# Delta-rule block steps: each vector instruction split over two halves of the value columns and interleaved

## The chip, the cores and the metric

The kernel runs on one core of one Trainium2 chip. The metric is device time in microseconds (us), median of several runs. TensorE (PE), VectorE (DVE), ScalarE (ACT), GpSimd (POOL) and SyncE (SP) each run their own instruction stream and are ordered by semaphores alone.

## The reference, cut to what matters

The program is a four-layer network on 32 x 256 tokens of 128 features, in float32. The change touches the attention of the third layer, a delta rule over 256 steps for each of 32 sequences and 16 heads. Keys and values of a head have 8 elements, so the state `Sm` of a head is an 8 x 8 matrix:

```python
def step(Sm, inp):
    qi, ki, vi, bi = inp
    Sk = jnp.einsum('bhkv,bhk->bhv', Sm, ki)
    upd = ki[..., :, None] * (vi - Sk)[..., None, :]
    Sm = Sm + bi[..., None, None] * upd
    oi = jnp.einsum('bhkv,bhk->bhv', Sm, qi)
    return (Sm, oi)
S0 = jnp.zeros((B, Hh, dk, dv), q.dtype)
_, out = jax.lax.scan(step, S0, (qt, kt, vt, bt))
```

A step needs the state that the step before it has left. The eight value columns (index v) of a state do not mix: each column is its own recurrence.

## The kernel before, in words

The 32 sequences are cut into four parts of 8. In a part, 16 heads x 8 sequences fill the 128 partitions, so one vector instruction advances 128 states at once. Class `DeltaRule` holds a part's recurrence. `prepare` (four pieces) rewrites the inputs so that two steps can be taken together; `block` (L1539) takes one such pair of steps, and there are `BLOCKS` = 128 of them in a part.

A block is four VectorE instructions, each of which waits on a semaphore that the one before it raises. They are called P, R, O and S here:

- **P** (L1544) multiplies the state `terms[:, 0]` (8 value columns x 8 key elements) with four vectors from `mq`, into a slot of `ring`: 256 products a partition. It waits for `state_ready`.
- **R** (L1549) sums 9 elements for each of 32 results (8 products and a ninth element, placed there by ScalarE) into `ur`: 288 elements read, 32 written. It waits for `products_ready` and for `placed`.
- **O** (L1554) forms the outer product of the two steps' errors in `ur` with their keys in `kk`, into `terms[:, 1:3]`: 128 elements. It waits for `errors_ready`.
- **S** (L1556) sums the old state and the two outer products into the other state buffer: 192 elements read, 64 written. It waits for `outer_ready`; the next block's P waits for it.

Blocks are handed out in groups of four (`GROUP`), one group in each slot of another stage, and four slots go to `prepare` first. So a part has 32 slots with four blocks each. The recurrence of parts 0 to 2 is laid into the experts' stage `l1f_experts` of the next part (stages 1 to 3, traced as `l1e`; stage 0 has none), that of part 3 into the first call of `l2_output` (`l2o`).

In `l1f_experts` a slot is one of 36 pairs of a token chunk and an expert. VectorE takes the slot's four blocks (`rule.advance`), then one instruction that weights the expert's output into `wy` (L1678, or L1681 for the ninth expert); in three of the 36 slots it also splits the next chunk in two (L205, L1662). GpSimd waits for `wy` and adds it to `x` (L1633, 128 x 512, both operands in SBUF). ScalarE runs four Gelu instructions (L1644) and a copy (L1650), then `place` (L1576), which copies the ninth elements of a later group into the ring and waits on `errors_ready` for the blocks that had that part of the ring before. TensorE's experts follow.

In `l2_output` a slot is a piece of a chain per pair of token chunks: VectorE does a group of blocks, then two instructions that TensorE waits for (L1968, L1973, L1978, or L1987 for each of four quarters of the feed-forward), with L1990 and L1994 at the end of a pair. No GpSimd instruction of 512 elements runs there, only a small power (L1940, 128 x 4).

SP loads a part's inputs at the stage's start (`load`) and stores its outputs once `errors_ready` has counted all blocks (`store`).

Of the kernel before, what the change touches and what calls it, by code (L numbers as in the profile page):

```python
# [17 lines left out]
ALU = mybir.AluOpType  # L18
AX = mybir.AxisListType
# [506 lines left out]
def bcast(ap, axis, n):  # L526

    a = ap.unsqueeze(axis)
    shape = list(a.shape)
    shape[axis] = n  # L530
    return a.to_broadcast(shape)
# [895 lines left out]
class DeltaRule:  # L1427
# [5 lines left out]
    H, HD, BG = 16, 8, 8  # L1433
# [45 lines left out]
            sp.dma_start(self.ur[:, self.HD + d, :], self.by_dim("q", d)).then_inc(self.q_loaded, 16)  # L1479

    def store(self, sp):
        sp.wait_ge(self.errors_ready, self.BLOCKS)
        for d in range(self.HD):
            sp.dma_start(self.by_dim("o", d), self.ur[:, self.HD + d, :]).then_inc(self.stored, 16)
        sp.wait_ge(self.stored, self.HD * 16)

    def prepare(self, dve, step):
        nc, HD, B = self.nc, self.HD, self.BLOCKS
        if step == 0:
            self.ch = Chain(dve, self.pre_step, 0, 0)  # L1490
        ch = self.ch
        kk, m, q, u = self.kk[:, :, :], self.mq[:, :, :, 0], self.ur[:, HD:2 * HD, :], self.ur[:, 0:HD, :]
        moved, r = self.mq[:, :, :, 1], q
        pair = lambda a: a.rearrange("p d (n j) -> p d n j", j=2)
        first, second = (lambda a: pair(a)[:, :, :, 0]), (lambda a: pair(a)[:, :, :, 1])
        narrow = self.tmp.rearrange("p (d n) -> p d n", n=B)
        wide = self.tmp.rearrange("p (d t) -> p d t", t=S)
        halves = (slice(0, HD // 2), slice(HD // 2, HD))
        beta2 = self.beta.rearrange("p (n j) -> p n j", j=2)[:, :, 1]
        own = self.half[0]  # L1500

        def then(op):
            ch.wait(ch.mark(op))

        if step == 0:
            nc.vector.memset(self.terms[:, 0, 0, :, :], 0.0).then_inc(self.state_ready, 1)
            dve.wait_ge(self.beta_loaded, 16)
            dve.wait_ge(self.k_loaded, HD * 16)
            then(nc.vector.tensor_tensor(narrow, first(kk), second(kk), ALU.mult))
            then(nc.vector.tensor_reduce(self.gram, narrow.rearrange("p d n -> p n d"), AX.X, ALU.add))  # L1510
            then(nc.vector.tensor_tensor(self.gram, self.gram, beta2, ALU.mult))
            ch.mark(nc.vector.scalar_tensor_tensor(m, kk, -1.0, bcast(self.beta, 1, HD), ALU.mult, ALU.mult))
            dve.wait_ge(self.v_loaded, HD * 16)
            then(nc.vector.tensor_tensor(u, u, bcast(self.beta, 1, HD), ALU.mult))
        elif step == 1:
            dve.wait_ge(self.q_loaded, HD * 16)
            then(nc.vector.tensor_tensor(narrow, first(kk), second(q), ALU.mult))
            then(nc.vector.tensor_reduce(self.cross, narrow.rearrange("p d n -> p n d"), AX.X, ALU.add))
            for n, half in enumerate(halves):
                then(nc.vector.tensor_tensor(wide, kk[:, half, :], q[:, half, :], ALU.mult))  # L1520
                then(nc.vector.tensor_reduce(self.half[n], wide.rearrange("p d t -> p t d"), AX.X, ALU.add))
            then(nc.vector.tensor_tensor(own, own, self.half[1], ALU.add))
        elif step == 2:
            then(nc.vector.tensor_tensor(narrow, first(m), bcast(self.gram, 1, HD), ALU.mult))
            then(nc.vector.tensor_tensor(second(m), second(m), narrow, ALU.subtract))
            then(nc.vector.tensor_tensor(narrow, first(u), bcast(self.gram, 1, HD), ALU.mult))
            then(nc.vector.tensor_tensor(second(u), second(u), narrow, ALU.subtract))
            for half in halves:
                then(nc.vector.tensor_tensor(wide, m[:, half, :], bcast(own, 1, HD // 2), ALU.mult))
                then(nc.vector.tensor_tensor(moved[:, half, :], q[:, half, :], wide, ALU.add))  # L1530
        else:
            then(nc.vector.tensor_tensor(narrow, first(m), bcast(self.cross, 1, HD), ALU.mult))
            then(nc.vector.tensor_tensor(second(moved), second(moved), narrow, ALU.add))
            then(nc.vector.tensor_tensor(r, u, bcast(own, 1, HD), ALU.mult))
            then(nc.vector.tensor_tensor(narrow, first(u), bcast(self.cross, 1, HD), ALU.mult))
            nc.vector.tensor_tensor(second(r), second(r), narrow, ALU.add).then_inc(self.pre_ready, 1)
            dve.wait_ge(self.pre_ready, 1)

    def block(self, dve, b):  # L1539
        nc, HD = self.nc, self.HD  # L1540
        t, slot, cur = slice(2 * b, 2 * b + 2), b % self.RING, b % 2
        terms, prod = self.terms[:, cur, :, :, :], self.ring[:, 2 * slot:2 * slot + 2, :, :]
        dve.wait_ge(self.state_ready, b + 1)
        nc.vector.tensor_tensor(prod.rearrange("p t (a v) k -> p (t a) v k", a=2)[:, :, :, 0:HD], bcast(terms[:, 0, :, :], 1, 4),  # L1544
                                bcast(self.mq[:, :, t, :].rearrange("p d t a -> p (t a) d"), 2, HD),
                                ALU.mult).then_inc(self.products_ready, 1)
        dve.wait_ge(self.products_ready, b + 1)
        dve.wait_ge(self.placed, b // self.GROUP + 1)
        nc.vector.tensor_reduce(self.ur[:, :, t].rearrange("p v t -> p t v"), prod, AX.X,  # L1549
                                ALU.add).then_inc(self.errors_ready, 1)  # L1550
        dve.wait_ge(self.errors_ready, b + 1)
        errors = bcast(self.ur[:, 0:HD, t].rearrange("p v t -> p t v"), 3, HD)
        keys = bcast(self.kk[:, :, t].rearrange("p d t -> p t d"), 2, HD)
        nc.vector.tensor_tensor(terms[:, 1:3, :, :], errors, keys, ALU.mult).then_inc(self.outer_ready, 1)  # L1554
        dve.wait_ge(self.outer_ready, b + 1)
        nc.vector.tensor_reduce(self.terms[:, 1 - cur, 0, :, :].rearrange("p v k -> p (v k)"),  # L1556
                                terms.rearrange("p s v k -> p (v k) s"), AX.X, ALU.add).then_inc(self.state_ready, 1)

    def advance(self, dve, slot):
        if slot < self.PRE:  # L1560
# [5 lines left out]
    def place(self, act, slot):  # L1566
        g = slot + 1 - self.PRE
        if not 0 <= g < self.GROUPS:
            return
        if g < 2:  # L1570
            act.wait_ge(self.pre_ready, 1)
        else:
            act.wait_ge(self.errors_ready, (g - 1) * self.GROUP)
        n = 2 * self.GROUP
        at = g % 2 * n
        self.nc.scalar.activation(self.ring[:, at:at + n, :, self.HD],  # L1576
                                  self.ur[:, :, g * n:(g + 1) * n].rearrange("p v t -> p t v"),
                                  ACT.Copy).then_inc(self.placed, 1)
# [1310 lines left out]
```

## Time and profile before

| what | value |
|---|---|
| time before, median of 3 runs | 6375.72 us (6374.42 to 6385.59) |
| the profiled execution's own time | 6386.19 us |
| its span, first to last instruction | 6384.3 us |
| TensorE matmul busy | 5277.5 us, 83% |
| VectorE busy | 3823.3 us, 60%, 7223 instructions |
| ScalarE busy | 2375.6 us, 37% |
| GpSimd busy | 1017.1 us, 16% |
| HBM traffic over the span | 9 GB/s |

Shares over the whole span average stages with different limits, so the stages that hold the change are read by themselves. "Busy" of a matmul is modelled from pipelined records. The start of a row and its duration are in us in the timeline, with two decimals; the mean in a grouped row is in ns. Two rows of one engine may overlap by a little: the next instruction is already started while the last results of the one before are written.

### The profile page before, as it was taken

What the parts mean: (1) busy time and instruction counts of PE and PEld (TensorE: products, weight loads), DVE (VectorE), ACT (ScalarE), POOL (GpSimd) and SP (SyncE); (2) the same over time, 40 slices, a digit from 0 to 9 for tenths busy, and PEclk for the clock granted to TensorE, in tenths of its full rate; (3) what the DMA queues carried; (4) which work ended last, traced back from release to release, by engine and by line L of the source; (5) the groups of instructions that cost most, each with busy time, mean ns of one, the idle gap of its engine ahead of it and who ended that gap; (6) DMA issues with size and microseconds to landing.
All of it is one profiled execution on the core that took longest, in us unless ns stands there. A gap on an engine that the chain in (4) does not pass through costs nothing. (4 is left out here: it accounts for less than half of the span.)

```text
span 6384.3 us, 68881 instructions
## 1 busy us (share of the span) xinstructions
PE 5277.5 (83%) x22652; PEld 3029.6 (47%) x22652; DVE 3823.3 (60%) x7223; ACT 2375.6 (37%) x4011; POOL 1017.1 (16%) x1443
## 2 busy tenths in 40 slices
PE   7989898887888888498887877855578999997998
PEld 3444444453444444365554545432234555554554
DVE  5555555564554544512996978968854454445666
ACT  4656555513444444053332333321123444442221
POOL 2222222203122222111111111110002000000000
PEclk9989898978999998598897988967788999998999
DMA  1000000000000000000001001010000000000000
GB/s 47 1 1 1 1 1 1 2 0 4 0 0 0 0 0 30 0 2 22 20 1 48 1 14 34 1 60 7 7 15 10 0 0 0 0 0 11 0 0 27
DMA packets 31088, 58.44 MB, mean 9 GB/s; under 512 B 4017, under 2 KB 21297, under 8 KB 30001
## 3 DMA queue, kind: packets, MB, share of 16 engines
q1 hardware_dynamic: 30896, 56.12, 2.6%
q8 instruction: 92, 1.51, 0.1%
q14 instruction: 100, 0.81, 0.0%
HBM read 34.61 MB, written 21.50 MB: 9 GB/s over the span
## 5 line engine op out<-in xcount | busy, mean ns | idle before, releaser
L1715 PE MATMUL l1e_ps<-l1e_hg,l1f_w 128*128 128x512 f32 x1152 | 524.0, 598 | 8.0 <-ACT l1e_hg L1644 8.0
L211 PE MATMUL l1e_ps<-l1e_n_high,l1f_w_high 128*128 128x512 f32 x576 | 268.3, 466 | 216.8 <-ACT l1e_hg L1644 164.5
L1633 POOL TENSOR_TENSOR x<-x,l1e_wy 128x512 f32<-128x512 f32 x144 | 229.4, 1593 | 1276.6 <-DVE l1e_wy L1678 1172.7
L1644 ACT ACTIVATE l1e_hg<-l1e_ps,l1f_w 128x512 f32<-128x512 f32 x576 | 364.8, 685 | 31.0 <-PE l1e_ps L213 25.6
L1715 PEld LDWEIGHTS l1e_ps<-l1e_hg,l1f_w 128*128 128x128 f32 x1152 | 222.3, 193 | 234.3 <-issue 221.3
L517 POOL TENSOR_TENSOR l0a_ga<-l0a_ga,l0a_y 128x512 f32<-128x512 f32 x128 | 168.8, 1318 | 799.3 <-ACT l0a_ga L430 661.1
L2463 PE MATMUL l3a_ps<-l3a_qe,l3a_key 128*128 128x512 f32 x512 | 264.8, 599 | 16.5 <-ACT l3a_negT L2287 16.5
L979 DVE TENSOR_REDUCE l1a_mx<-l1a_ps 128x2 f32<-128x512 f32 (+1 forms) x384 | 232.4, 680 | 72.5 <-PE l1a_ps L1083 72.5
L360 PE MATMUL l0a_ps<-l0a_y,l0a_w 128*128 128x512 f32 x512 | 240.0, 614 | 18.1 <-ACT l0a_h L426 15.2
L212 PE MATMUL l1e_ps<-l1e_n_rest,l1f_w_high 128*128 128x512 f32 x576 | 251.2, 436 | 0.0
L213 PE MATMUL l1e_ps<-l1e_n_high,l1f_w_rest 128*128 128x512 f32 x576 | 250.8, 435 | 0.0
L211 PEld LDWEIGHTS l1e_ps<-l1e_n_high,l1f_w_high 128*128 128x128 f32 x576 | 122.0, 212 | 267.7 <-ACT l1e_hg L1644 167.8
L1576 ACT ACTIVATE l1e_rec_ring<-l1e_rec_ur 128x128 f32<-128x128 f32 x96 | 42.2, 440 | 544.5 <-DVE l1e_rec_ur L1549 480.7
L1544 DVE TENSOR_TENSOR l1e_rec_ring<-l1e_rec_terms,l1e_rec_mq 128x256 f32<-128x256 f32 x384 | 232.2, 605 | 9.9
L2290 ACT ACTIVATE l3a_probs<-l3a_ps 128x512 f32<-128x512 f32 x256 | 153.0, 598 | 207.9 <-PE l3a_ps L2466 207.9
L2442 PE MATMUL l3a_ps<-l3a_key,l3a_qe 128*128 128x256 f32 x1024 | 228.0, 381 | 0.7 <-ACT l3a_qe L2280 0.7
L367 PE MATMUL l0a_ps<-l0a_h,l0a_w 128*128 128x512 f32 x512 | 224.9, 592 | 0.0
L914 ACT ACTIVATE l1a_probs<-l1a_ps 128x512 f32<-128x512 f32 x384 | 193.2, 631 | 63.6 <-PE l1a_ps L1114 63.6
L486 DVE RECIPROCAL l0a_junk<-l0a_den 128x512 f32<-128x512 f32 x64 | 214.6, 3353 | 2.2
L2442 PEld LDWEIGHTS l3a_ps<-l3a_key,l3a_qe 128*128 128x128 f32 x1024 | 193.2, 190 | 35.2 <-issue 7.2
L1678 DVE SCALAR_TENSOR_TENSOR l1e_wy<-l1e_ps,l1f_w,l1e_gs 128x512 f32<-128x512 f32 x128 | 95.4, 745 | 189.1 <-PE l1e_ps L1715 188.7
L1554 DVE TENSOR_TENSOR l1e_rec_terms<-l1e_rec_ur,l1e_rec_k 128x128 f32<-128x128 f32 x384 | 197.4, 514 | 13.3
(532 smaller groups left out, 11747.8 us busy)
## 6 DMA issues: line engine op xcount, KB each, us to landing
x<-in_x SPq DMA_DIRECT2D x1, 4096.0 KB, 12.1
l2a_v_scratch<-l2p_v SPq DMA_DIRECT2D x16, 256.0 KB, 2.4
l2a_q_scratch<-l2p_q SPq DMA_DIRECT2D x16, 256.0 KB, 3.7
l2a_k_scratch<-l2p_k SPq DMA_DIRECT2D x16, 256.0 KB, 4.3
l2o_o<-l2a_o_scratch SPq DMA_DIRECT2D x16, 256.0 KB, 3.2
out_xt<-x SPq DMA_DIRECT2D x1, 4096.0 KB, 11.1
l0a_w<-in_l_attention SPq DMA_DIRECT2D x1, 3098.0 KB, 10.2
l1e_rec_k<-l2a_k_scratch SPq DMA_DIRECT2D x24, 128.0 KB, 2.3
```

The source lines that it names most:

```text
L211: nc.tensor.matmul(out, lh, rh, start=start, stop=False)
L212: nc.tensor.matmul(out, lh, rr, start=False, stop=False)
L213: return nc.tensor.matmul(out, lr, rh, start=False, stop=stop)
L360: nc.tensor.matmul(bank[s][j % 2][:, :], wt("w1", i, j * P, P), y[s][:, :], start=True, stop=True).then_inc(h_ready, 1)
L367: mm = nc.tensor.matmul(bank[s][0][:, :], wt("w2", i, j * P, P), h[s][:, j, :], start=j == 0, stop=j == HT - 1)
L979: nc.vector.tensor_reduce(mx[:, b * 2 + qt, h0:h0 + (g - 1) * J + 1:J], bank[n % RING][:, :].rearrange("p (g c) -> p g c", g=g), AX.X, ALU ...
L1544: nc.vector.tensor_tensor(prod.rearrange("p t (a v) k -> p (t a) v k", a=2)[:, :, :, 0:HD], bcast(terms[:, 0, :, :], 1, 4), bcast(self.mq[ ...
L1633: nc.gpsimd.tensor_tensor(xs, xs, wy[:, n % 2, :], ALU.add).then_inc(summed, 1)
L1644: nc.scalar.activation(hg[:, n % 2, j, :], bank[j][:, :], ACT.Gelu_apprx_tanh, bias=b1[:, e, j:j + 1]).then_inc(hg_ready, 1)
L1715: mm = nc.tensor.matmul(bank[4 + n % 2][:, :], w2[:, e, j, :], hg[:, n % 2, j, :], start=j == 0, stop=j == FT - 1)
L2442: mm = nc.tensor.matmul(bank[u % RING][:, i * S:(i + 1) * S], qe[:, 2 * hp + i, t * P:(t + 1) * P], key[:, b * S:(b + 1) * S], start=True, ...
L2463: nc.tensor.matmul(bank[u % RING][:, :], key[:, t * P:(t + 1) * P], qe[:, 2 * hp:2 * hp + 2, b * S:(b + 1) * S], start=True, stop=False)
```

## The change

Each of the four instructions of a block becomes two, one for value columns 0 to 3 and one for 4 to 7. They are issued as P0 P1 R0 R1 O0 O1 S0 S1, each waiting for the instruction of its own half alone. Every semaphore of the block counts twice as far, and so do the counts that ScalarE's `place` and SP's `store` wait for.

```diff
     def store(self, sp):
-        sp.wait_ge(self.errors_ready, self.BLOCKS)
+        sp.wait_ge(self.errors_ready, 2 * self.BLOCKS)
...
-            nc.vector.memset(self.terms[:, 0, 0, :, :], 0.0).then_inc(self.state_ready, 1)
+            nc.vector.memset(self.terms[:, 0, 0, :, :], 0.0).then_inc(self.state_ready, 2)
...
-        dve.wait_ge(self.state_ready, b + 1)
-        nc.vector.tensor_tensor(prod.rearrange("p t (a v) k -> p (t a) v k", a=2)[:, :, :, 0:HD], bcast(terms[:, 0, :, :], 1, 4),
-                                bcast(self.mq[:, :, t, :].rearrange("p d t a -> p (t a) d"), 2, HD),
-                                ALU.mult).then_inc(self.products_ready, 1)
-        dve.wait_ge(self.products_ready, b + 1)
+        by_vector = prod.rearrange("p t (a v) k -> p (t a) v k", a=2)
+        by_kind = prod.rearrange("p t (a v) k -> p t a v k", a=2)
+        values = self.ur[:, :, t].rearrange("p (a v) t -> p t a v", a=2)
+        keys = self.kk[:, :, t].rearrange("p d t -> p t d")
+        halves = (slice(0, HD // 2), slice(HD // 2, HD))
+        for n, half in enumerate(halves):
+            dve.wait_ge(self.state_ready, 2 * b + n + 1)
+            nc.vector.tensor_tensor(by_vector[:, :, half, 0:HD], bcast(terms[:, 0, half, :], 1, 4),
+                                    bcast(self.mq[:, :, t, :].rearrange("p d t a -> p (t a) d"), 2, HD // 2),
+                                    ALU.mult).then_inc(self.products_ready, 1)
         dve.wait_ge(self.placed, b // self.GROUP + 1)
-        nc.vector.tensor_reduce(self.ur[:, :, t].rearrange("p v t -> p t v"), prod, AX.X,
-                                ALU.add).then_inc(self.errors_ready, 1)
-        dve.wait_ge(self.errors_ready, b + 1)
-        errors = bcast(self.ur[:, 0:HD, t].rearrange("p v t -> p t v"), 3, HD)
-        keys = bcast(self.kk[:, :, t].rearrange("p d t -> p t d"), 2, HD)
-        nc.vector.tensor_tensor(terms[:, 1:3, :, :], errors, keys, ALU.mult).then_inc(self.outer_ready, 1)
-        dve.wait_ge(self.outer_ready, b + 1)
-        nc.vector.tensor_reduce(self.terms[:, 1 - cur, 0, :, :].rearrange("p v k -> p (v k)"),
-                                terms.rearrange("p s v k -> p (v k) s"), AX.X, ALU.add).then_inc(self.state_ready, 1)
+        for n, half in enumerate(halves):
+            dve.wait_ge(self.products_ready, 2 * b + n + 1)
+            nc.vector.tensor_reduce(values[:, :, :, half], by_kind[:, :, :, half, :], AX.X,
+                                    ALU.add).then_inc(self.errors_ready, 1)
+        for n, half in enumerate(halves):
+            dve.wait_ge(self.errors_ready, 2 * b + n + 1)
+            nc.vector.tensor_tensor(terms[:, 1:3, half, :], bcast(values[:, :, 0, half], 3, HD),
+                                    bcast(keys, 2, HD // 2), ALU.mult).then_inc(self.outer_ready, 1)
+        for n, half in enumerate(halves):
+            dve.wait_ge(self.outer_ready, 2 * b + n + 1)
+            nc.vector.tensor_reduce(self.terms[:, 1 - cur, 0, half, :], terms[:, :, half, :].rearrange("p s v k -> p v k s"),
+                                    AX.X, ALU.add).then_inc(self.state_ready, 1)
...
-            act.wait_ge(self.errors_ready, (g - 1) * self.GROUP)
+            act.wait_ge(self.errors_ready, 2 * (g - 1) * self.GROUP)
```

## Rows read from the trace of the kernel before

**Rows 1.** Stretch, length, busy PE, PEld, DVE, ACT, POOL: experts' stage 1, output stage.

```profile
3030.00:3377.00 347.00, 270.56 (x852) 165.36 (x853) 315.48 (x584) 116.53 (x210) 61.43 (x38) 0.89 0.04 13
...
4270.00:4680.00 410.00, 211.65 (x456) 98.70 (x456) 327.27 (x646) 47.39 (x92) 16.40 (x12) 0.73 0.07 21
```

**Rows 2.** VectorE by line, stage 1's slots with blocks: busy us, mean ns, idle before.

```profile
L1544 DVE TENSOR_TENSOR l1e_rec_ring<-l1e_rec_terms,l1e_rec_mq 128x256 f32<-128x256 f32 x128 | 77.4, 605 | 3.3
L1554 DVE TENSOR_TENSOR l1e_rec_terms<-l1e_rec_ur,l1e_rec_k 128x128 f32<-128x128 f32 x128 | 65.7, 513 | 4.4
L1549 DVE TENSOR_REDUCE l1e_rec_ur<-l1e_rec_ring 128x32 f32<-128x288 f32 x128 | 58.2, 455 | 4.4
L1556 DVE TENSOR_REDUCE l1e_rec_terms<-l1e_rec_terms 128x64 f32<-128x192 f32 x127 | 47.4, 374 | 4.4
L1678 DVE SCALAR_TENSOR_TENSOR l1e_wy<-l1e_ps,l1f_w,l1e_gs 128x512 f32<-128x512 f32 x29 | 21.5, 743 | 0.0
```

**Rows 3.** The same view, output stage's slots with blocks.

```profile
L1544 DVE TENSOR_TENSOR l2o_rec_ring<-l2o_rec_terms,l2o_rec_mq 128x256 f32<-128x256 f32 x128 | 76.3, 596 | 3.3
L1549 DVE TENSOR_REDUCE l2o_rec_ur<-l2o_rec_ring 128x32 f32<-128x288 f32 x128 | 58.2, 455 | 7.1 <-ACT l2o_rec_ring L1576 2.9
L1554 DVE TENSOR_TENSOR l2o_rec_terms<-l2o_rec_ur,l2o_rec_k 128x128 f32<-128x128 f32 x128 | 49.2, 385 | 4.4
L1556 DVE TENSOR_REDUCE l2o_rec_terms<-l2o_rec_terms 128x64 f32<-128x192 f32 x127 | 47.4, 373 | 4.4
L1987 DVE TENSOR_TENSOR l2o_sg<-l2o_sg,l2o_ps 128x512 f32<-128x512 f32 x43 | 28.0, 681 | 22.2 <-PE l2o_ps L2030 22.2
```

**Rows 4.** Timeline, VectorE and GpSimd around one slot of stage 1: start, duration.

```profile
3252.38 0.75 DVE L1678 SCALAR_TENSOR_TENSOR l1e_wy<-l1e_ps,l1f_w,l1e_gs 128x512 f32<-128x512 f32 x1
...
3261.25 0.74 DVE L1678 SCALAR_TENSOR_TENSOR l1e_wy<-l1e_ps,l1f_w,l1e_gs 128x512 f32<-128x512 f32 x1
3261.91 0.62 DVE L1544 TENSOR_TENSOR l1e_rec_ring<-l1e_rec_terms,l1e_rec_mq 128x256 f32<-128x256 f32 x1
3262.07 1.62 POOL L1633 TENSOR_TENSOR x<-x,l1e_wy 128x512 f32<-128x512 f32 x1 [7.25 <-DVE l1e_wy L1678]
3262.56 0.46 DVE L1549 TENSOR_REDUCE l1e_rec_ur<-l1e_rec_ring 128x32 f32<-128x288 f32 x1
3263.05 0.89 DVE L1554 TENSOR_TENSOR l1e_rec_terms<-l1e_rec_ur,l1e_rec_k 128x128 f32<-128x128 f32 x1
```

**Rows 5.** VectorE by line, contiguous operands at two sizes, whole span.

```profile
L193 DVE TENSOR_TENSOR l2p_newton<-l2p_rms 128x128 f32<-128x128 f32 x48 | 14.0, 293 | 1.6
L1520 DVE TENSOR_TENSOR l1e_rec_ring<-l1e_rec_k,l1e_rec_ur 128x1024 f32<-128x1024 f32 x6 | 7.4, 1226 | 0.2
L544 DVE TENSOR_REDUCE l0f_rank<-l0f_gt 128x32 f32<-128x256 f32 x16 | 6.7, 420 | 0.6
L544 DVE TENSOR_REDUCE l3f_rank<-l3f_gt 128x64 f32<-128x1024 f32 x16 | 19.5, 1220 | 0.5
```

**Rows 6.** Twelve reductions in a row without a wait: grouped row, then timeline.

```profile
L979 DVE TENSOR_REDUCE l1a_mx<-l1a_ps 128x2 f32<-128x512 f32 x256 | 155.9, 680 | 72.5 <-PE l1a_ps L1083 72.5
...
2090.70 7.26 DVE L979 TENSOR_REDUCE l1a_mx<-l1a_ps 128x2 f32<-128x512 f32 x12
```

**Rows 7.** Timeline, output stage: two short instructions between an S and its P.

```profile
4374.73 0.37 DVE L1556 TENSOR_REDUCE l2o_rec_terms<-l2o_rec_terms 128x64 f32<-128x192 f32 x1
4375.02 0.22 DVE L1973 TENSOR_SCALAR l2o_mseps<-l2o_ps 128x4 f32<-128x4 f32 x2
4375.16 0.58 DVE L1544 TENSOR_TENSOR l2o_rec_ring<-l2o_rec_terms,l2o_rec_mq 128x256 f32<-128x256 f32 x1
```

**Rows 8.** Timeline, first layer: two independent VectorE instructions (first alone, then both), GpSimd.

```profile
81.36 0.48 DVE L489 SCALAR_TENSOR_TENSOR l0a_vv<-l0a_qq,l0a_kv,l0a_junk 128x256 f32<-128x256 f32 x1
...
81.36 1.89 DVE L489 SCALAR_TENSOR_TENSOR l0a_vv<-l0a_qq,l0a_kv,l0a_junk 128x256 f32<-128x256 f32 x2
...
81.47 1.49 POOL L517 TENSOR_TENSOR l0a_ga<-l0a_ga,l0a_y 128x512 f32<-128x512 f32 x1 [0.26 <-ACT l0a_ga L419]
```

## The prediction

> **What bounds the kernel now.** I read the busy time by stretch first, because shares over the whole span mix stages with different limits. In an experts' stage that carries the recurrence VectorE is busy 315 of 347 us, in the output stage 327 of 410 us; no other engine comes near it in the second, and TensorE has 271 us in the first [rows 1]. Next come VectorE's groups by line. In stage 1 the instruction that needs TensorE's result (L1678) never waited: 0.0 us idle over 29 of them, and P, R, O and S have 3 to 4 us of idle each in 128 blocks [rows 2]. So in its 32 slots with blocks VectorE is the bound, and what a slot costs is read from VectorE alone. In the output stage VectorE waits for TensorE 22 us before L1987, 22 of 410, and by the code the first of a pair's four has no group ahead of it; so there too most of a block's time is on the path [rows 1, 3]. The timeline of one slot then shows the order, and who stands in whose way: 8.87 us from one L1678 to the next (3252.38 to 3261.25) [rows 4].
>
> **What the parts of a slot cost.** Two things are to be seen in these rows besides durations. First, a dependent instruction starts after the end of the one before it: the idle before R, O and S is 4.4 us in 128, that is 34 ns each [rows 2]. An independent one starts before that end: twelve reductions of 680 ns took 7.26 us, so each of the 11 steps saved (12 x 0.680 - 7.26) / 11 = 82 ns [rows 6]. Second, in every slot GpSimd's addition (L1633) and VectorE's two-input products get in each other's way. In the slot shown GpSimd starts at 3262.07 while P runs to 3262.53, ends at 3263.69, 1.16 us after P, and O, begun at 3263.05, ends 0.25 us after GpSimd, at 0.89 us in place of 0.39 [rows 4]. R between them ran its usual 0.46. O's mean of 513 ns fits one such O of four: (4 x 513 - 890) / 3 = 387 ns for the others, so GpSimd costs a slot 0.50 us now [rows 2, 4].
>
> The sum for a slot before: 4 x (605 + 455 + 387 + 374) = 7284, L1678 743, the stop 503, 15 dependent steps x 34 = 510, less 2 independent ones x 82 = 164: 8876 ns, against 8.87 us read off [rows 2, 4, 6].
>
> **What a half costs.** The trace has no half instruction; I take the duration as a fixed part plus a part that goes with the elements. Contiguous products cost 293 ns for 128 elements and 1226 for 1024, so 1.04 a element and 160 fixed; reductions 420 for 256 and 1220 for 1024, so 153 fixed [rows 5]. The strided operands of P and O raise the part by element (P: (605 - 160) / 256 = 1.74 ns), and that is halved with the elements. The bounds for P are 303 (no fixed part) and 605 (nothing but); the rows of the same two operations at two sizes exclude both ends, and I take their fixed part. What they leave open is whether strides also raise it: 10 ns more on P and O would make each of their halves 5 longer, 10 us over 2048 of them, and that is kept for the range. Halves: P 382, R 304, O 274, S 264, sum 1224 in place of 1821; in the output stage 378, 304, 272, 263, sum 1217 in place of 1809 [rows 2, 3, 5].
>
> **Whether the hand-over is hidden.** In the new order a consumer comes two instructions after its producer. Each instruction holds the engine for its duration less 82 ns. S0 ends 264 ns after its start, P0 of the next block is due 2 x (264 - 82) = 364 after it: 100 ns to spare where a dependent step needs 34. For the others the spare is 110 (O to S) to 218 (P to R). The row nearest to this is in the output stage: S ends at 4375.10, two short instructions follow, and P, which waits for that S, starts at 4375.16, 0.06 us after S and still 0.08 before the end of the second short one [rows 7]. With 0.06 all of the step was hidden, so I take it as hidden with 100, and the 32 block instructions of a slot and L1678 make 33 steps of -82.
>
> **What GpSimd costs then.** P0 and P1 are both two-input products, back to back. GpSimd asks while P0 runs, as now. The nearest row is a pair of independent two-input products in the first layer: the first runs from 81.36 to 81.84, GpSimd comes at 81.47 and ends at 82.96, and the second, due at about 81.76, ends only at 83.25: GpSimd got in between them [rows 8]. So I let it in between P0 and P1. It ends 1.16 us after P0, P1 0.25 later, 1.41 after P0 where it would have ended 382 - 82 = 0.30 after: the stop is 1.11 us instead of 0.50. It was partly covered by R before, and R0 now stands behind P1. The bounds: 0.66, if VectorE keeps the port (worked out below), and 1.62, if P1 stood for the whole of GpSimd's row [rows 4]; the upper would add 49 us, but 0.46 of that row is GpSimd's own wait for P, so I take 1.11.
>
> **The sum.** A slot after: 8 x 1224 = 9792, L1678 743, the stop 1110, less 33 x 82 = 2706: 8939 ns, 63 more than before; 96 such slots in three stages: +6.0 us. The blocks alone gain 0.55 us a slot, GpSimd takes 0.61 back. Output stage, a group of four: before 4 x 1809 + 15 x 34 = 7746, after 8 x 1217 - 31 x 82 = 7194: -552 ns, 32 groups: -17.7 us. Together -12 us (rounded).
>
> Costed at nothing: the waits of ScalarE's copy and of SP's stores on doubled counts. Both wait for R1 of a block, which has O0, O1, S0, S1 behind it as R had O and S; behind ScalarE's wait stand the Gelus, which VectorE did not miss (0.0 idle before L1678) [rows 2]. Their cover gone, each place would cost VectorE what R's idle shows now in the output stage, 2.9 us over the part [rows 3]. The wait for `placed` still stands right ahead of the sums; behind it are R0 and R1 and all that follows, as R was. The memset and the DMAs are as they were.
>
> The profiled execution took 6386.2 us, 10.5 over the median of 6375.7. So the profile would go to 6374, the median to **6364 us**. About 0.2% (12.8 us) is what a measurement of this kernel can tell from no change; the forecast lies just inside it.
>
> **The rivals.**
> *Hand-over exposed (slower).* The price is up to 34 + 82 = 116 ns at each of 96 x 33 + 32 x 31 = 4160 steps, 483 us in all, so 6847 us at the worst; 2.8 ns a step take the 12 us away, and 6 ns a step make it slower by over 0.2%. It would act where the spare time is smallest, at S to P and O to S. For it: the spare is only some 100 ns, and no row shows eight such waits in a row. Against it: the 0.06 us that sufficed [rows 7]. I give it 17 in 100, mostly at 6 to 30 ns a step (6364 and 25 to 125: 6389 to 6489). By the Trainium skill, page "VectorE: DVE Perf Modes", section "The DRAIN you can't avoid", the next instruction does not start until the pipe is empty, semaphore or not, so that the count of instructions is what costs; by that the time would be the worst one above, and 3 of the 17 stand for it. Rows 6, where steps without a wait start 82 ns early, speak against that.
>
> *VectorE keeps the port over both halves (faster).* P1 runs on, GpSimd ends 1.16 us after P1, and O0, 64 elements, ends 0.14 later: 1.60 us after P0 instead of 0.94, a stop of 0.66. That saves 0.45 us in 96 slots, 43 us: 6321. Rows 8 speak against it; but GpSimd came there on another pair of instructions. 10 in 100.
>
> *The output stage's gain is not seen at the end.* TensorE's chain, idle before L1987 for 22 us already [rows 3], ends last instead: only +6 is left, 6382. Against it: those 22 us of 410 leave VectorE last nearly everywhere else [rows 1, 3]. 11 in 100. That the change doesn't split what it says can be left out: the diff halves every operand of the block.
>
> **How the numbers follow.** My own case has 62 in 100, and 10 us for P's and O's fixed part, 1 ns on every half (4 us) and 0.05 us on the stop (5 us) make it 6344 to 6384: 26 faster by over 0.2%, 30 within, 6 slower. With the rivals: faster 26 + 10 = 0.36, within 30 + 11 = 0.41, slower 6 + 17 = 0.23. The range takes in the port's case below and the small end of the exposed hand-over above: 6320 to 6392.
>
> **What would show it.** Right: eight groups of 128 a stage at 382, 304, 274, 264 ns with no idle before them; of each four P1 one at 1.49 us and O0 never stopped; slots of 8.94 us; groups of 7.2 us in the output stage, which is some 17 us shorter. Idle before R0, O0, S0 or P0 shows the hand-over exposed; O0 stopped and P1 not shows the port kept; more idle before L1987 shows the third. The forecast is wrong if halves cost more than half plus the fixed part, which the mean by line would tell at once.

## The result, and the profile after

The changed kernel takes 6293.47 us, median of 3 runs (6284.88 to 6297.88), against 6375.72 before: a ratio of 0.9864 with a 95% interval of 0.9842 to 0.9887. That is 82 us faster, where 12 were forecast, and below the range of 6320 to 6392. The profiled execution took 6293.47 us itself, its span 6291.7.

First the length of the stages. From the first P of a part to SP's first store of its outputs, right behind the last R, the windows view shows for experts' stage 1 before (columns as in [rows 1]):

```profile
3081.00:3366.90 285.90, 234.84 (x736) 142.75 (x736) 269.31 (x549) 101.13 (x187) 51.55 (x32) 0.92 0.00 1
```

and for the same stretch after, and the output stage's:

```profile
3075.00:3341.40 266.40, 221.57 (x736) 133.14 (x736) 266.30 (x1059) 101.01 (x187) 52.90 (x32) 0.97 0.00 1
```

```profile
4262.80:4578.40 315.60, 180.87 (x398) 84.52 (x397) 269.28 (x1114) 42.50 (x84) 12.03 (x10) 0.77 0.03 7
```

A stage is 19.5 us shorter, three of them 58; the output stage's stretch, 338.4 us before (4334.3 to 4672.7), is 22.8 us shorter. Together that is 81 us, near the 82 of the medians, so the gain is in the 96 and 32 slots that were changed. The two profiled spans differ by more, 92.6 us, as the execution profiled before lay 10.5 us above its median; 6 of the other 11 us lie ahead of the first block. VectorE's idle time in stage 1 is gone: it is 269.3 busy of 285.9 us before, 266.3 of 266.4 after. It does the same elements in twice as many instructions and no longer pauses between them.

VectorE's groups by line in that stage after, against [rows 2]:

```profile
L1550 DVE TENSOR_TENSOR l1e_rec_ring<-l1e_rec_terms,l1e_rec_mq 128x128 f32<-128x128 f32 x256 | 89.4, 389 | 0.0
L1560 DVE TENSOR_TENSOR l1e_rec_terms<-l1e_rec_ur,l1e_rec_k 128x64 f32<-128x64 f32 x255 | 76.0, 337 | 0.0
L1556 DVE TENSOR_REDUCE l1e_rec_ur<-l1e_rec_ring 128x16 f32<-128x144 f32 x256 | 64.7, 293 | 0.0
L1564 DVE TENSOR_REDUCE l1e_rec_terms<-l1e_rec_terms 128x32 f32<-128x96 f32 x254 | 53.6, 251 | 0.0
L1686 DVE SCALAR_TENSOR_TENSOR l1e_wy<-l1e_ps,l1f_w,l1e_gs 128x512 f32<-128x512 f32 x29 | 21.5, 741 | 0.0
```

No idle time stands before any of them: each hand-over is hidden. R and S are some 11 and 13 ns shorter than the forecast's 304 and 264. P's mean is near its 382 and O's far above its 274, because stops are in them; the view of one line (shortest, median, longest) parts them:

```profile
L1550 DVE TENSOR_TENSOR l1e_rec_ring<-l1e_rec_terms,l1e_rec_mq x768: 350/372/1512, 3075.0 to 4122.9; 128x128 f32<-128x128 f32 x192
```

```profile
L1560 DVE TENSOR_TENSOR l1e_rec_terms<-l1e_rec_ur,l1e_rec_k x768: 244/263/1005, 3077.1 to 4123.8; 128x64 f32<-128x64 f32 x192
```

The timeline shows who is stopped where, against [rows 4]; a row x2 holds both halves. "The port" is, as in the prediction, the name for what GpSimd's addition and VectorE's two-input products take in turn (R, which reads one tensor, ran its usual 0.46 us beside the addition [rows 4]):

```profile
3225.70 0.74 DVE L1686 SCALAR_TENSOR_TENSOR l1e_wy<-l1e_ps,l1f_w,l1e_gs 128x512 f32<-128x512 f32 x1
3226.36 0.68 DVE L1550 TENSOR_TENSOR l1e_rec_ring<-l1e_rec_terms,l1e_rec_mq 128x128 f32<-128x128 f32 x2
3226.52 1.69 POOL L1641 TENSOR_TENSOR x<-x,l1e_wy 128x512 f32<-128x512 f32 x1 [6.52 <-DVE l1e_wy L1686]
3226.95 0.51 DVE L1556 TENSOR_REDUCE l1e_rec_ur<-l1e_rec_ring 128x16 f32<-128x144 f32 x2
3227.38 1.14 DVE L1560 TENSOR_TENSOR l1e_rec_terms<-l1e_rec_ur,l1e_rec_k 128x64 f32<-128x64 f32 x2
3228.44 0.43 DVE L1564 TENSOR_REDUCE l1e_rec_terms<-l1e_rec_terms 128x32 f32<-128x96 f32 x2
3228.78 0.67 DVE L1550 TENSOR_TENSOR l1e_rec_ring<-l1e_rec_terms,l1e_rec_mq 128x128 f32<-128x128 f32 x2
...
3230.48 0.66 DVE L1550 TENSOR_TENSOR l1e_rec_ring<-l1e_rec_terms,l1e_rec_mq 128x128 f32<-128x128 f32 x2
...
3234.94 0.74 DVE L1686 SCALAR_TENSOR_TENSOR l1e_wy<-l1e_ps,l1f_w,l1e_gs 128x512 f32<-128x512 f32 x1
3235.60 1.81 DVE L1550 TENSOR_TENSOR l1e_rec_ring<-l1e_rec_terms,l1e_rec_mq 128x128 f32<-128x128 f32 x2
3235.77 1.40 POOL L1641 TENSOR_TENSOR x<-x,l1e_wy 128x512 f32<-128x512 f32 x1 [7.56 <-DVE l1e_wy L1686]
3237.34 0.50 DVE L1556 TENSOR_REDUCE l1e_rec_ur<-l1e_rec_ring 128x16 f32<-128x144 f32 x2
```

In the first slot both P halves run through (0.68 us), GpSimd's row is 1.69 us long (1.26 at its shortest) and O0 is stopped (1.14 for the pair, where the later pairs take 0.44 to 0.45). So it is in 84 of the 96 slots: the rival "VectorE keeps the port over both halves", O0 stopped by 0.70 us. In the other 12 GpSimd gets in between P0 and P1, as forecast: the pair takes 1.81, P1 alone 1.50 of it, against 1.49 forecast. These are the first two slots of each stage and those just behind a split of the next chunk. A block without a stop takes 1.70 us (3228.78 to 3230.48); the forecast had 2 x (382 + 304 + 274 + 264 - 4 x 82) = 1792 ns. Before, a block took 1961 ns: the steps from the start of one instruction to the start of the next were 638, 489, 426 and 408 (medians, as all steps here).

In the output stage, against [rows 3]:

```profile
L1556 DVE TENSOR_REDUCE l2o_rec_ur<-l2o_rec_ring 128x16 f32<-128x144 f32 x256 | 65.7, 301 | 2.7 <-ACT l2o_rec_ring L1584 2.2 <-DVE l2o_rec_ring L1550 0.5
L1995 DVE TENSOR_TENSOR l2o_sg<-l2o_sg,l2o_ps 128x512 f32<-128x512 f32 x43 | 28.1, 688 | 21.7 <-PE l2o_ps L2038 21.7
L1998 DVE TENSOR_TENSOR l2o_h<-l2o_h,l2o_ps 128x512 f32<-128x512 f32 x10 | 6.9, 688 | 21.9 <-PE l2o_ps L2043 21.9
```

ScalarE's copy costs R0 2.2 us in all, 2.9 before. The wait for TensorE ahead of `l2o_sg` did not grow (21.7, L1987 before 22.2 [rows 3]), but that ahead of `l2o_h` did, from 16.8 us before (the line is L1990 there):

```profile
L1990 DVE TENSOR_TENSOR l2o_h<-l2o_h,l2o_ps 128x512 f32<-128x512 f32 x10 | 6.9, 686 | 16.8 <-PE l2o_ps L2035 16.8
```

### The profile page after: what moved, and what is told of

Read it like the earlier page. It is cut to its first block and busy times, and to the rows that moved or that the text cites. A ratio compares the mean times of both kernels' runs of the same rounds, so it can differ in the third digit from the quotient of the medians.

```text
span 6291.7 us, 70881 instructions
## 1 busy us (share of the span) xinstructions
PE 5197.4 (83%) x22604; PEld 2982.9 (47%) x22652; DVE 3802.5 (60%) x9271; ACT 2373.7 (38%) x4011; POOL 1020.2 (16%) x1443
## 5 line engine op out<-in xcount | busy, mean ns | idle before, releaser
L211 PE MATMUL l1e_ps<-l1e_n_high,l1f_w_high 128*128 128x512 f32 x576 | 252.5, 438 | 204.4 <-ACT l1e_hg L1652 152.4
L1723 PEld LDWEIGHTS l1e_ps<-l1e_hg,l1f_w 128*128 128x128 f32 x1152 | 219.7, 191 | 234.8 <-issue 222.6
L1550 DVE TENSOR_TENSOR l1e_rec_ring<-l1e_rec_terms,l1e_rec_mq 128x128 f32<-128x128 f32 x768 | 268.9, 391 | 0.0
L212 PE MATMUL l1e_ps<-l1e_n_rest,l1f_w_high 128*128 128x512 f32 x576 | 234.8, 408 | 0.0
L213 PE MATMUL l1e_ps<-l1e_n_high,l1f_w_rest 128*128 128x512 f32 x576 | 233.8, 406 | 0.0
L1560 DVE TENSOR_TENSOR l1e_rec_terms<-l1e_rec_ur,l1e_rec_k 128x64 f32<-128x64 f32 x768 | 229.5, 339 | 0.0
L1686 DVE SCALAR_TENSOR_TENSOR l1e_wy<-l1e_ps,l1f_w,l1e_gs 128x512 f32<-128x512 f32 x128 | 95.3, 745 | 189.3 <-PE l1e_ps L1723 188.8
```

Source lines behind the costliest of these rows:

```text
L211: nc.tensor.matmul(out, lh, rh, start=start, stop=False)
L212: nc.tensor.matmul(out, lh, rr, start=False, stop=False)
L213: return nc.tensor.matmul(out, lr, rh, start=False, stop=stop)
L1550: nc.vector.tensor_tensor(by_vector[:, :, half, 0:HD], bcast(terms[:, 0, half, :], 1, 4), bcast(self.mq[:, :, t, :].rearrange("p d t a -> ...
L1560: nc.vector.tensor_tensor(terms[:, 1:3, half, :], bcast(values[:, :, 0, half], 3, HD), bcast(keys, 2, HD // 2), ALU.mult).then_inc(self.ou ...
L1723: mm = nc.tensor.matmul(bank[4 + n % 2][:, :], w2[:, e, j, :], hg[:, n % 2, j, :], start=j == 0, stop=j == FT - 1)
```

## The experiments

Four questions were left: what the split costs and what laying the chains into each other brings; why the halves hold the engine for less than forecast; what GpSimd takes back; and who gets the port between two products. All kernels start from the changed one unless said otherwise. Where no interval is given, a time is that of a single run; seven runs of the kernel before spread over 12 us (6372.69 to 6384.67). The first four ran beside a run of the kernel before of 6372.06 us.

**One half after the other.** The same eight instructions and waits, in the order P0 R0 O0 S0 P1 R1 O1 S1 (the edit in short):

```diff
+        for n, half in enumerate(halves):
+            (P of this half)
+            (R of this half)
+            (O of this half)
+            (S of this half)
```

> The eight half instructions of a block in the order P0 R0 O0 S0 P1 R1 O1 S1: split, but not laid into each other, so that nearly every step is dependent again. Theory A (an instruction that starts while the one before it is finishing is recorded about 10 ns shorter; a half that starts after a wait costs the fixed part of 160 or 153 ns plus half of the rest): means of 382, 304, 274 (where GpSimd doesn't stop it) and 264 ns, some 34 ns between them. Theory B (the fixed part of these strided forms is near 140 ns wherever they stand): 372, 296, 264, 254 ns, as in the changed kernel. By A a block is 8 x (306 + 34) = 2720 ns against 1951 before, and the kernel takes about 6376 + 512 x 0.77 = 6770 us; by B 2650 ns and about 6735 us. If the split by itself brought the gain, it would stay near 6293.

It took 6695.05 us. VectorE's groups by line, stage 1:

```profile
L1550 DVE TENSOR_TENSOR l1e_rec_ring<-l1e_rec_terms,l1e_rec_mq 128x128 f32<-128x128 f32 x254 | 94.2, 371 | 0.0
L1559 DVE TENSOR_TENSOR l1e_rec_terms<-l1e_rec_ur,l1e_rec_k 128x64 f32<-128x64 f32 x254 | 86.5, 340 | 8.8
L1556 DVE TENSOR_REDUCE l1e_rec_ur<-l1e_rec_ring 128x16 f32<-128x144 f32 x254 | 77.4, 305 | 17.8 <-DVE l1e_rec_ring L1550 0.5
L1562 DVE TENSOR_REDUCE l1e_rec_terms<-l1e_rec_terms 128x32 f32<-128x96 f32 x254 | 66.9, 263 | 8.7
```

The timeline from an S1 on, over the next block's first half to the R1 behind it:

```profile
3101.02 0.26 DVE L1562 TENSOR_REDUCE l1e_rec_terms<-l1e_rec_terms 128x32 f32<-128x96 f32 x1
3101.20 0.37 DVE L1550 TENSOR_TENSOR l1e_rec_ring<-l1e_rec_terms,l1e_rec_mq 128x128 f32<-128x128 f32 x1
3101.68 0.30 DVE L1556 TENSOR_REDUCE l1e_rec_ur<-l1e_rec_ring 128x16 f32<-128x144 f32 x1
3102.01 0.27 DVE L1559 TENSOR_TENSOR l1e_rec_terms<-l1e_rec_ur,l1e_rec_k 128x64 f32<-128x64 f32 x1
3102.32 0.26 DVE L1562 TENSOR_REDUCE l1e_rec_terms<-l1e_rec_terms 128x32 f32<-128x96 f32 x1
3102.50 0.37 DVE L1550 TENSOR_TENSOR l1e_rec_ring<-l1e_rec_terms,l1e_rec_mq 128x128 f32<-128x128 f32 x1
3102.90 0.30 DVE L1556 TENSOR_REDUCE l1e_rec_ur<-l1e_rec_ring 128x16 f32<-128x144 f32 x1
```

Halves that wait last as long as forecast: R 305 (304), O 272 in the median (274), S 264 (264). Interleaved, the same instructions are recorded at 294, 263 and 251. So the size of these halves was right, and what was wrong is what an instruction in a row of overlapped ones takes. P starts without a wait in both orders, so its 382 is not shown. The time expected was 75 us too high mainly because in this order P of the other half never waits for the S ahead of it (it starts 0.18 us after that S does), which the sum had overlooked. In this order the split costs 6695 - 6372 = 323 us. Of this, 35 us are the late start of R0: 103 ns behind P0's end, where R1 starts 34 behind P1's, so (103 - 34) x 512 blocks. The order of the instructions, nothing else, gives back 6695 - 6293 = 402.

By the Trainium skill, page "VectorE: DVE Perf Modes", section "The DRAIN you can't avoid", a semaphore after each of eight copies cost nothing extra over one after the last, and the section "Rules for kernel authors" there says to keep the number of instructions low, not that of semaphores. These two kernels have the same number of both and lie 402 us apart, so here the number alone doesn't decide. The first of these sections also says "A next op that is not held starts earlier", which the rival in the prediction that goes by this page had left out; the halves without a wait agree with it: each starts some 80 ns before the end of the one ahead (R1 213 ns behind an R0 recorded at 294).

**A small addition on GpSimd.** GpSimd adds only 16 of 512 columns in the stages with a recurrence (the rest of `x` lacks the experts' sum there); once on the kernel before, once on the changed one:

```diff
-                        nc.gpsimd.tensor_tensor(xs, xs, wy[:, n % 2, :], ALU.add).then_inc(summed, 1)
+                        cols = slice(0, 16) if rule else slice(0, C)
+                        nc.gpsimd.tensor_tensor(xs[:, cols], xs[:, cols], wy[:, n % 2, cols], ALU.add).then_inc(summed, 1)
```

> The kernel before with GpSimd's addition cut to the first 16 of 512 columns in the stages that carry the recurrence (the rest of x stays without the experts' sum there). The stop of O, 0.50 us in 96 slots, should go: 48 us less, about 6328 us, with O at 387 ns or less everywhere.

> The changed kernel with the same cut (GpSimd adds 16 of 512 columns in the stages that carry the recurrence). The stops, 0.70 us in 84 slots and 1.12 in 12, should go: 72 us less, about 6221 us, 106 under the kernel before with the same cut: then the hidden hand-overs bring 106 and the port takes 24 of it back. If the port had no part in the difference between the two kernels, they would still be 82 apart; if part of the 82 came from the port, less.

They took 6332.10 and 6219.33 us, 4 above and 2 below what was expected. Without the stops the two orders lie 113 us apart; with them 82. The stops cost the kernel before 6372 - 6332 = 40 us and the changed one 6293 - 6219 = 74 (the 6293 from another set of runs, so this is good to some 10 us).

**Quarters.** Four chains of two value columns each, the same order:

```diff
-        halves = (slice(0, HD // 2), slice(HD // 2, HD))
+        halves = [slice(2 * n, 2 * n + 2) for n in range(4)]
```

> Four chains of two value columns in place of two of four, sixteen instructions a block. Halving what halving left: P 255, R 216, O 202, S 194 ns (372 less half of 605 - 372, and so on), each holding the engine 84 ns less than that: 4 x 531 = 2124 ns a block against 1702 with halves, so 512 x 0.42 = 216 us more, about 6509 us, with no idle before any of them. If the gain came from shorter instructions as such, it would go on, below 6293; if a step of the queue itself had a least time, the instructions would lie further apart than 110 to 171 ns.

It took 6518.65 us, 10 above the expectation. VectorE by line, stage 1:

```profile
L1550 DVE TENSOR_TENSOR l1e_rec_ring<-l1e_rec_terms,l1e_rec_mq 128x64 f32<-128x64 f32 x508 | 104.3, 267 | 0.0
L1560 DVE TENSOR_TENSOR l1e_rec_terms<-l1e_rec_ur,l1e_rec_k 128x32 f32<-128x32 f32 x509 | 89.3, 236 | 0.0
L1556 DVE TENSOR_REDUCE l1e_rec_ur<-l1e_rec_ring 128x8 f32<-128x72 f32 x508 | 79.6, 220 | 0.0
L1564 DVE TENSOR_REDUCE l1e_rec_terms<-l1e_rec_terms 128x16 f32<-128x48 f32 x512 | 69.3, 196 | 0.0
```

Again no idle time, so there was nothing left to hide, and the eight further instructions of a block are pure cost. The steps from start to start are 178, 135, 123 and 115 ns, four of each: 2204 ns a block, against 1711 in halves (292 + 290, 213 + 210, 181 + 182, 173 + 170). An instruction more costs (2204 - 1711) / 8 = 62 ns. If one costs the same from whole to halves, a block pays four of these there, 247, and still falls from 1961 to 1711: a hidden hand-over brings (1961 - 1711 + 247) / 4 = 124 ns. This estimate agrees with the steps of the halves in the two orders: a half with a wait takes its duration plus 34 ns, one without that duration less 91 to 93 (see below), 125 to 127 less. That is the balance of the change, 124 against 62, and it holds once, for two chains: with two there is no idle time left that four could hide.

**Who gets the port.** As nothing seemed to part the 84 slots from the 12 but the split running just ahead of L1686, theory C was that what runs there decides. The split was moved between the second and the third block; and, in two other kernels, a short instruction with two SBUF inputs or with one was put ahead of L1686 in every slot. The kernel before took 6381.28 us beside these (median of 7, 6372.69 to 6384.67).

```diff
+            if between and b == first + 2:
+                between()
```

> The changed kernel, with the splitting of the next chunk (L205 and the subtraction after it, in 3 of 36 slots of a stage) moved from just ahead of L1686 to between the slot's second and third block. In the changed kernel P1 is stopped in 12 of 96 slots and O0 in the other 84; the 12 are the first slot after the preparation and the slots after a split, where a product of two inputs in SBUF ran just ahead of L1686. Theory C (what ran just ahead of L1686 decides who gets the port between P0 and P1): 9 of the 12 become slots with O0 stopped, 3 remain, 9 x 0.38 = 3.4 us less. Rival D (something else of the splitting, such as its chunk's new operands, decides): 12 remain.

```diff
+                            nc.vector.tensor_tensor(extra[:, :], w[:, 0:16], b1[:, 0:4, :].rearrange("p e t -> p (e t)"), ALU.add)
```

> The changed kernel with one small product-like instruction of two inputs in SBUF (an addition of 128 x 16, into a tile that nothing reads) just ahead of L1686 in every slot with blocks. Theory C: P1 is stopped in all of these slots but for their first (95 or 96 of 96 with the first, which has the preparation ahead): 84 x 0.38 = 32 us more, and 96 x 0.10 for the instruction itself: about 6335 us. Rival D: P1 is stopped in 12 slots as before, about 6303 us.

```diff
+                            nc.vector.tensor_reduce(extra[:, :], w[:, 0:64].rearrange("p (n j) -> p n j", j=4), AX.X, ALU.add)
```

> The same with an instruction of one input there (a reduction of 128 x 64 to 16, some 0.14 us after overlap): 13 us more, about 6307 us. Theory C, if the instruction directly ahead of L1686 is what counts: P1 is stopped in 3 slots only, as the reduction stands after the split too; if anything of two inputs since the last reductions of a block counts: 12.

They took 6293.16 (ratio 0.9863, 0.9846 to 0.9879), 6299.01 and 6306.51 us, with P1 stopped in 5, 9 and 11 of the 96 slots. Moving the split away freed the six slots behind the later splits and one second slot, but an extra instruction ahead of every L1686 freed only three slots and one, and the other slots behind a split stayed as they were. Theory C falls.

Next, whether the kind of the instructions decides, as the pair in the first layer lost the port [rows 8] and is of another kind (scalar_tensor_tensor). Two independent instructions of 128 x 128 between L1686 and P0 (L1690 there), of that kind or of P's; the kernel before took 6372.50 us beside these:

```diff
+                            if n >= 4:
+                                for i in range(2):
+                                    nc.vector.scalar_tensor_tensor(extra[:, i, :], w[:, 0:P], 1.0, w[:, P:2 * P], ALU.mult, ALU.add)
```

> Two instructions scalar_tensor_tensor of 128x128, with two inputs in SBUF and independent of each other, run between wy and P0 in the 96 slots that hold a group. GpSimd's addition starts about 160 ns after the first of them. Theory D, the kind of instruction decides whether VectorE keeps the port to the next instruction (in the first layer, L489, GpSimd got in between two of these in 8 of 8 cases): the second of the pair is stopped for about 1.1 us, and neither P1 nor O0 any more; per slot 2 x 0.21 us of work and 1.12 - 0.70 us of longer stop, 0.84 us, over 96 slots 81 us, to about 6374. Theory E, the kind doesn't matter and VectorE keeps the port over back-to-back instructions in most slots: the second of the pair, P0 and P1 keep their 0.29 and 0.38 us, O0 is stopped as before for about 0.7 us: 96 x 0.42 us, to about 6334.

> The same two extra instructions as tensor_tensor, the kind that P0 and P1 are. Theory D: VectorE keeps the port over them, the second of the pair isn't stopped, O0 is stopped as before: 96 x 0.42 us more, about 6334. Theory E: the same as with scalar_tensor_tensor, whichever that gives. If GpSimd gets in between the two here, too, in most slots, then neither the kind nor chance explains why P1 was stopped in 12 of 96 slots only, and what differs is how long the first of two instructions runs when GpSimd begins to ask (0.29 against 0.38 us).

They took 6341.91 and 6332.52 us, within 8 of the figure of theory E (the kind doesn't matter), and both have the pattern of the changed kernel slot for slot: in 84 slots nothing but O0 is stopped, and in the same 12 the second of the pair is, in place of P1. The timeline with P's kind:

```profile
3228.38 0.47 DVE L1681 TENSOR_TENSOR l1e_extra<-l1f_w 128x128 f32<-128x128 f32 x2
3228.53 2.11 POOL L1642 TENSOR_TENSOR x<-x,l1e_wy 128x512 f32<-128x512 f32 x1 [6.50 <-DVE l1e_wy L1690]
3228.78 0.68 DVE L1550 TENSOR_TENSOR l1e_rec_ring<-l1e_rec_terms,l1e_rec_mq 128x128 f32<-128x128 f32 x2
3229.39 0.50 DVE L1556 TENSOR_REDUCE l1e_rec_ur<-l1e_rec_ring 128x16 f32<-128x144 f32 x2
3229.81 1.16 DVE L1560 TENSOR_TENSOR l1e_rec_terms<-l1e_rec_ur,l1e_rec_k 128x64 f32<-128x64 f32 x2
...
3238.03 1.61 DVE L1681 TENSOR_TENSOR l1e_extra<-l1f_w 128x128 f32<-128x128 f32 x2
3238.20 1.30 POOL L1642 TENSOR_TENSOR x<-x,l1e_wy 128x512 f32<-128x512 f32 x1 [7.55 <-DVE l1e_wy L1690]
```

GpSimd waits through four products in a row (its row grows to 2.11 us) until R0, which reads one tensor, lets it in. Between these two kinds of product it makes no difference here; why the pair in the first layer let GpSimd in stays open. So does what parts the 12 slots. In all 12 GpSimd had been idle for over 7.5 us, where most slots have some 6.5; but one other slot of the changed kernel (7.58 us), and seven in the kernel with the split moved, kept their P1 after as long an idle time, so that alone is no rule.

**The addition on VectorE.** If the port takes back 74 us, the addition of `wy` to `x` may be cheaper where it can't collide: on VectorE, between P1 and R0 of the next slot.

```diff
+                def add(n):
+                    dve.wait_ge(wy_ready, n + 1)
+                    xs = chunk_at(x, tokens(n // EX))
+                    nc.vector.tensor_tensor(xs, xs, wy[:, n % 2, :], ALU.add).then_inc(summed, 1)
```

> The changed kernel with the addition of wy to x taken from GpSimd to VectorE in the stages that carry the recurrence, between P1 and R0 of the next slot's first block. The stops go (84 x 0.70 + 12 x 1.12 = 72 us), the addition costs 96 x 0.60 = 58 us; in the four slots of preparation its cost and the stops that go there about cancel. About 12 us less than the changed kernel, 6281 us. If the stops are not GpSimd's doing, they stay and it is 58 us slower.

It took 6269.92 us (6266.10 to 6271.35), a ratio of 0.9828 (0.9811 to 0.9844) to the kernel before beside it, and beats both kernels. From the first P to the last `wy` its stages are 4.6 us shorter than the changed kernel's, 14 in all, as the expected stops and additions give (72 - 58); the other 10 or so lie outside these stretches, and why was not looked into. The timeline around an addition:

```profile
3105.69 0.75 DVE L1696 SCALAR_TENSOR_TENSOR l1e_wy<-l1e_ps,l1f_w,l1e_gs 128x512 f32<-128x512 f32 x1
3106.35 0.68 DVE L1550 TENSOR_TENSOR l1e_rec_ring<-l1e_rec_terms,l1e_rec_mq 128x128 f32<-128x128 f32 x2
3106.93 0.70 DVE L1681 TENSOR_TENSOR x<-x,l1e_wy 128x512 f32<-128x512 f32 x1
3107.53 0.52 DVE L1558 TENSOR_REDUCE l1e_rec_ur<-l1e_rec_ring 128x16 f32<-128x144 f32 x2
```

It holds VectorE for 0.60 us (3106.93 to 3107.53), against 0.70 for the stop, and O0 behind it is no longer stopped. GpSimd, which looked like free help, cost more here than doing the work on VectorE, the engine that is the bound.

## Why the prediction was wrong

Its mechanism was right: VectorE is the bound, the hand-over of a block is paid four times, and two chains hide it wholly (0.0 idle before every half in the stages). The rival of an exposed hand-over, 17 in 100, did not come. Of what was costed at nothing, ScalarE's copy cost nothing new (2.2 us, 2.9 before), and no row shows a cost of SP's stores or the memset. Three terms were off.

**"Each instruction holds the engine for its duration less 82 ns."** This is the step that failed first. The 82 came from rows of instructions that don't wait [rows 6], but the durations of the halves from rows in which every instruction waits for the one ahead [rows 2, 3]. As shown by the same halves in the two orders, one that doesn't wait is recorded some 10 ns shorter, and its step is what it takes after a wait less 91 to 93 ns: 305 - 212 for R, 272 - 181 for O, 264 - 172 for S. (With the small addition on GpSimd the halves are recorded only 3 to 6 ns shorter, at the same steps; the step is what counts.) The trace of before had it, in additions of the same shape, the first with a wait ahead, the second without (0.0 idle) and at a step of 602 ns, 91 less than 693:

```profile
L1003 DVE TENSOR_TENSOR x<-x,l1a_rsum 128x512 f32 x15 | 10.4, 693 | 2.2
L1994 DVE TENSOR_TENSOR x<-x,l2o_h 128x512 f32<-128x512 f32 x16 | 10.3, 684 | 0.0
```

Per block 1711 in place of 1792 ns: 81 x 4 x 96 = 31 us in the three stages. In the output stage the steps sum to 1695 in place of 2 x (1217 - 4 x 82) = 1778: 83 x 128 = 11 us.

**"So I let it in between P0 and P1."** True of 12 slots with the very duration forecast, false of 84, where the stop was 0.70 us and not 1.11: 84 x 0.41 = 34 us. The rival had priced it well (0.66) but at 10 in 100, on the strength of one pair of instructions elsewhere [rows 8]. That pair did not speak for this place, and no row then showed the case itself. By the Trainium skill, page "SBUF — State Buffer", section "Who interferes with whom", the order of issue decides who blocks. The traces here agree for single instructions (O behind GpSimd's row in [rows 4]), but not for two in a row: GpSimd's row begins at 3226.52, before P1, and P1 goes first in 84 slots.

**"...so there too most of a block's time is on the path"** (output stage). Of 17.7 + 11 us that the blocks gave there, 5.1 went to a longer wait for TensorE ahead of `l2o_h` (16.8 to 21.9). That is the third rival at a fifth of its size.

The sum: -12 as forecast, -31, -34, -11, +5: -83, against -82 measured. With the steps and the longer wait alone (6364 - 31 - 11 + 5 = 6327) or the port alone (6330) the time would have stayed in the range; the three gains have the same sign, and the range, built from one case at a time, didn't hold them together. The allowance for the halves' cost had been 1 ns on each, where the shift was 10.

## What to carry to other kernels

On an engine that is the bound, a chain of dependent short instructions pays a hand-over at every link, and two independent chains laid into each other hide it: here 124 ns gained a link for 62 ns paid an instruction added, so two chains paid and four didn't. Reckon in steps from start to start, taken from instructions in the state (waiting or overlapped) that they will have. Where GpSimd shares work with a VectorE that is the bound, price what its two-input operations stop, and compare it with doing the work on VectorE.

## What the runs showed that was not expected

- VectorE kept a waiting GpSimd out over four two-input products in a row (its row 2.11 us, against 1.26 at its shortest), in 84 of 96 slots, and lost the port after the first of them in the same 12 slots in three kernels. What decides is open.
- The recorded duration of an overlapped instruction is soft: P's median is 372 ns in the changed kernel and 380 in the one with the small addition, at the same step of 292 to the next P. The steps of all halves agree between these two to 3 ns.
- In the order of one half after the other R0 starts 103 ns behind P0's end, where 34 is the rule for R1 and all others. R0 alone has a second wait ahead of it, on `placed`, and there it stands before the wait on P0. In the kernel before, R has both waits in the opposite order and starts 34 ns behind P. This was not pursued.
- TensorE's mean granted clock over stage 1's stretch was 0.97 where it had been 0.92 (1.0 is the 2.4 GHz level), and the same 736 matmuls took 221.6 in place of 234.8 us. VectorE never waits for them there.
